# Woven rounds, scores in 64-row halves, a folded query weight and an exponential read from PSUM in a decoder layer

### Which function is being tuned?

```python
# self-attention: qkv = x @ W_qkv, 16 heads of 16, position i sees j with i - 64 < j <= i
scores = einsum('bhsd,bhtd->bhst', q, k) * SCALE + window_mask
out = (softmax(scores) @ v) @ W_out
x = layernorm(x + out)
# cross-attention, one head of 256
query, key, value = x @ Wq + bq, ctx @ Wk + bk, ctx @ Wv + bv
x = layernorm(x + softmax(query @ key.T / 16) @ value)
# experts
gates = sigmoid(x @ expert_sel.T); keep the top 4 of 32
x = layernorm(x + sum_e gate_e * (relu(x @ keys[e]) @ values[e]))
```

### Which lines change?

The rounds are cut into eight half-slots, and the front of batch b+1 is woven into round b. A score call now makes two groups: the heads that lie in rows 0 to 63 go to one bank, those in rows 64 to 127 to another, with alternating matmuls. Wq is multiplied into the context keys once for all batches, and the query bias enters the cross scores through a matmul with ones. VectorE writes the negated maximum, and ScalarE reads the scores from PSUM in four calls with that maximum as bias; the scale of the scores moves into the copy of q. The normed x2 is kept once and copied to its four places later. Only the core of the diff follows; the waits, the bank tables, and the order on the other engines change to match.

```diff
+    HK = P // 2
+    BANK_AT = [0, 1, 2, 0, 1, 2, 0, 2]
+    SINCE = [2, 5, 3, 3, 3, 3, 3, 2]
+    PIECES = 13
...
+        k2w = ctx_room[:, 0:DC * B * LK].rearrange("p (c k) -> p c k", c=DC)
+        k2b = ctx_t
+        ones_f = ctx2_room[:, 0:P]
+        wq_t = spare_t
...
+                elif i == 2 * DC:
+                    pe.wait_ge(weights_in, 16 * (2 + PAIRS))
+                    for k in range(DC):
+                        for c in range(DC):
+                            last = pe.transpose(bank[:, k * D + c * P:k * D + c * P + P], wq_sb[:, c, k * P:k * P + P], ident[:])
...
+                    if i == PIECES - 2 * DC:
+                        pe.wait_ge(ctx_added, 2 * DC + 1)
+                    c, h = (i - PIECES + 2 * DC) // 2, (i - PIECES + 2 * DC) % 2
                     o = bank[:, 0:HB * LK]
                     f = slice(h * HB * LK, (h + 1) * HB * LK)
-                    pe.matmul(o, wk_sb[:, c * P:c * P + P], ctx_t[:, f], start=True, stop=False)
-                    last = pe.matmul(o, wk2_sb[:, c * P:c * P + P], ctx2_t[:, f], start=False, stop=True)
+                    for k in range(DC):
+                        last = pe.matmul(o, wq_t[:, k, c * P:c * P + P], k2t[:, k, f], start=(k == 0), stop=(k == DC - 1))
...
-            def score(b, g):
-                qb, c = g // DC, g % DC
+            def score(b, qb):
+
                 k0, kw = keys_of(qb)
+                g = 2 * qb
                 n = b * NG + g
-                o = bank_s[g % SG]
-                w(pe, sub_done, n - before(g) + 1)
-                pe.matmul(o[:, 0:GP * kw], ident_bf[:], (mask0 if qb == 0 else mask)[:].rearrange("p a j -> p (a j)"),
-                          start=True, stop=False, skip_group_check=True)
-                for a in range(GP):
-                    if g == 0:
-                        pe.wait_ge(qx_in[a], b * 32 + 32)
-                    last = pe.matmul(o[:, a * kw:a * kw + kw], qx[:, c * NQ + qb, 2 * a:2 * a + 2, :].rearrange("p h q -> p (h q)"),
-                                     kt[:, c, k0:k0 + kw], start=False, stop=True, skip_group_check=True)
-                last.then_inc(s_ready, 1)
+                if qb == 0:
+                    pe.wait_ge(freed["k"], b + 1)
+                w(pe, exp_done, n + max(0 - SINCE[g], 1 - SINCE[g + 1]) + 1)
+                banks = [bank_s[BANK_AT[g]], bank_s[BANK_AT[g + 1]]]
+                for o in banks:
+                    pe.matmul(o[:, 0:GP * kw], ident_bf[:], (mask0 if qb == 0 else mask)[:].rearrange("p a j -> p (a j)"),
+                              start=True, stop=False, skip_group_check=True)
+                for c in range(DC):
+                    for i in range(2):
+                        for r in range(2):
+                            a = 2 * r + i
+                            if qb == 0 and c == 0:
+                                pe.wait_ge(qx_in[a], b * 32 + 32)
+                            f, at = slice(HK * r, HK * r + HK), (c * 2 + i) * kw
+                            last = pe.matmul(banks[r][:, at:at + kw], qx[f, c * NQ + qb, 2 * a:2 * a + 2, :].rearrange("p h q -> p (h q)"),
+                                             kt[f, c, k0:k0 + kw], start=False, stop=True, skip_group_check=True)
+                last.then_inc(s_ready, 2)
...
+            def tail_cs(t1):
+
+                bank_free(pe, "cs", t1 + 1)
+                pe.wait_ge(freed["x1t"], t1 + 1)
+                pe.wait_ge(k2b_step, 3)
+                o = job_bank["cs"]
+                for t in range(TB):
+                    pe.matmul(o[:, t * LK:t * LK + LK], ones_f, k2b[:, bass.ds(t1 * LK, LK)], start=True, stop=False)
+                    for k in range(DC):
+                        last = pe.matmul(o[:, t * LK:t * LK + LK], x1t[:, k, t * P:t * P + P],
+                                         k2w[:, k, bass.ds(t1 * LK, LK)], start=False, stop=(k == DC - 1))
+                last.then_inc(done["cs"], 1)
...
+            def round_(b, att, front, tail, late):
+                t1, t2 = b - 1, b - 2
+                first = isinstance(b, int) and b == 0
+                if att:
+                    score(b, 1)
+                    turn_probs(b, 0)
+                if front:
+                    front_xt(b + 1)
+                if tail:
+                    attend(t1, 7)
+
+                if att:
+                    turn_probs(b, 1)
+                if front:
+                    front_q(b + 1)
+                if att:
+                    attend(b, 0)
+                if tail:
+                    tail_at(t1)
+
+                if att:
+                    score(b, 2)
+                    turn_probs(b, 2)
+                    attend(b, 1)
+                if first:
+                    make_context(0)
+                    make_context(1)
+                if tail:
+                    tail_op(t1)
+                if late:
+                    late_x2t(t2)
+
+                if att:
+                    turn_probs(b, 3)
+                if front:
+                    front_k(b + 1)
+                if att:
+                    attend(b, 2)
+                if first:
+                    for i in range(2, 5):
+                        make_context(i)
+                if late:
+                    late_lg(t2)
+
+                if att:
+                    score(b, 3)
+                    turn_probs(b, 4)
+                    attend(b, 3)
+                if first:
+                    for i in range(5, 8):
+                        make_context(i)
+                if tail:
+                    tail_x1t(t1)
+
+                if att:
+                    turn_probs(b, 5)
+                    attend(b, 4)
+                if first:
+                    for i in range(8, 11):
+                        make_context(i)
+                if tail:
+                    tail_cs(t1)
+                if late:
+                    late_rk(t2)
+
+                if front:
+                    score(b + 1, 0)
+                if att:
+                    turn_probs(b, 6)
+                    attend(b, 5)
+                if first:
+                    for i in range(11, PIECES):
+                        make_context(i)
+                if tail:
+                    tail_p2t(t1)
+
+                if att:
+                    turn_probs(b, 7)
+                if front:
+                    if first:
+                        pe.wait_ge(ctx_added, PIECES)
+                    front_v(b + 1)
+                if att:
+                    attend(b, 6)
+                if tail:
+                    tail_co(t1)
...
             def exps(b, g):
-                kw = keys_of(g // DC)[1]
+                kw = keys_of(g // 2)[1]
                 n = b * NG + g
-                act.wait_ge(sub_done, n + 1)
-                act.activation(pb[g % SG][:, 0:GP * kw], pb[g % SG][:, 0:GP * kw], ACT.Exp, scale=DH ** -0.5)\
-                    .then_inc(exp_done, 1)
+                u = BANK_AT[g]
+                act.wait_ge(mx_done, n + 1)
+                w(act, t_done, n - SINCE[g] + 1)
+                for a in range(GP):
+                    f = slice(a * kw, a * kw + kw)
+                    ins = act.activation(pb[u][:, f], bank_s[u][:, f], ACT.Exp, bias=mx[u][:, a:a + 1])
+                ins.then_inc(exp_done, 1)
...
+                act.activation(qt[:].rearrange("p c s -> p (c s)"), job_bank["q"][:, 0:DC * S], ACT.Copy, scale=DH ** -0.5)\
+                    .then_inc(freed["q"], 1)
...
+            def bias_scores():
+
+                dve.wait_ge(weights_in, 16 * (2 + PAIRS))
+                dve.wait_ge(ctx_made, PIECES)
+                dve.wait_ge(ctx_added, PIECES)
+                dve.memset(ones_f, 1.0).then_inc(k2b_step, 1)
+                dve.tensor_scalar(k2b[:], k2t[:, 0, :], bq_sb[:, 0:1], None, ALU.mult).then_inc(k2b_step, 1)
+                dve.wait_ge(k2b_step, 2)
+                dve.scalar_tensor_tensor(out=k2b[:], in0=k2t[:, 1, :], scalar=bq_sb[:, 1:2], in1=k2b[:],
+                                         op0=ALU.mult, op1=ALU.add).then_inc(k2b_step, 1)
...
-                s3 = bank_s[g % SG][:, 0:GP * kw].rearrange("p (a j) -> p a j", a=GP)
+                u = BANK_AT[g]
                 dve.wait_ge(s_ready, n + 1)
-                dve.tensor_reduce(mx[g % SG][:], s3, AX.X, ALU.max).then_inc(mx_done, 1)
-                w(dve, t_done, n - before(g) + 1)
-                dve.wait_ge(mx_done, n + 1)
-                dve.tensor_tensor(out=pb[g % SG][:, 0:GP * kw].rearrange("p (a j) -> p a j", a=GP), in0=s3,
-                                  in1=mx[g % SG][:].unsqueeze(2).broadcast_to([P, GP, kw]), op=ALU.subtract)\
-                    .then_inc(sub_done, 1)
+                dve.tensor_reduce(mx[u][:], bank_s[u][:, 0:GP * kw].rearrange("p (a j) -> p a j", a=GP), AX.X, ALU.max,
+                                  negate=True).then_inc(mx_done, 1)
...
-                if not isinstance(t2, int) or t2 < B - 1:
-
```

(273 more changed lines are left out.)

279 lines of the change are left out of this document (90 added, 189 removed).

### What did one profiled run look like?

How to read it: one execution, slowest core, us unless ns; L and a number is a source line. 1 busy time by engine, 2 the same in 40 slices (tenths; PEclk the granted TensorE clock), 3 DMA queues, 4 the chain that set the end, 5 groups by cost and what they waited for, 6 DMA issues and landing times.

```text
span 527.3 us, 10098 instructions
## 1 busy us (share of the span) xinstructions
PE 422.4 (80%) x2845; PEld 367.3 (70%) x2845; DVE 347.0 (66%) x978; ACT 193.5 (37%) x484; POOL 164.4 (31%) x190
## 2 busy tenths in 40 slices
PE   6899899999999999999999867207998898994000
PEld 5467789898898998988989845207987787873000
DVE  3346276786886877868868844534877677774196
ACT  1013245343442552434425412013655455551025
POOL 6000000005014032050040320550777777777200
PEclk9689999999999999999999866556999999998555
DMA  6520240323504414235034110225566666560594
GB/s 161 134 89 1 49 143 22 99 73 113 159 12 120 140 60 128 82 104 165 3 107 140 41 40 0 81 82 160 157 182 186 186 178 182 175 185 12 211 412 173
DMA packets 60928, 62.59 MB, mean 119 GB/s; under 512 B 16521, under 2 KB 54758, under 8 KB 60907
## 3 DMA queue, kind: packets, MB, share of 16 engines
q1 hardware_dynamic: 53227, 45.46, 30.3%
q0 software_dynamic: 7680, 16.87, 8.9%
HBM read 35.94 MB, written 27.36 MB: 120 GB/s over the span
## 4 chain that ended last, share of the span: by engine, by line
PE 54%; DVE 15%; issue 10%; DMA 9%; POOL 6%; ACT 2%; SPq 2%; POOLq 1%; DVEq 0%; ACTq 0%
PE bank_o L613 9%; PE bank_s L588 9%; PE bank_m L564 8%; PE bank_m L573 6%; PE bank_t L598 4%; POOL parts L505 4%; POOL rows L494 3%; PE bank_m L782 3%; DMA parts<-qx,xs 2%; PE bank_s L762 2%; PE bank_s L583 2%; DVE pb L966 2%; PE bank_m L556 2%; DVE mx L963 2%; PE bank_m L773 2%
## 5 line engine op out<-in xcount | busy, mean ns | idle before, releaser
L494 POOL DMA_INDIRECT rows<-xs,slot x56 | 54.2, 967 | 273.1 <-DVE slot L1119 258.2
L588 PEld LDWEIGHTS bank_s<-kt,qx 128*128 128x128 f32 x512 | 67.9, 197 | 5.0 <-DMA qx<-qt 1.8
L613 PEld LDWEIGHTS bank_o<-vw,pt 128*128 128x128 f32 (+1 forms) x512 | 64.4, 195 | 10.1 <-issue 9.7
L613 PE MATMUL bank_o<-vw,pt 128*128 128x33 f32 (+1 forms) x512 | 66.8, 275 | 4.3 <-DVE att L983 4.3
L588 PE MATMUL bank_s<-kt,qx 128*128 128x128 f32 (+1 forms) x512 | 68.6, 279 | 1.5 <-DMA qx<-qt 1.5
L801 ACT ACTIVATE pb<-pb 128x512 f32<-128x512 f32 (+1 forms) x64 | 36.9, 576 | 52.8 <-DVE pb L966 52.6
L505 POOL DMA_INDIRECT parts<-qx,xs x48 | 47.3, 985 | 14.6 <-issue 11.9
L809 ACT ACTIVATE pt<-bank_t 128x512 f32<-128x512 f32 (+1 forms) x64 | 37.9, 591 | 31.6 <-PE bank_t L598 31.1
L963 DVE TENSOR_REDUCE mx<-bank_s 128x4 f32<-128x512 f32 (+1 forms) x64 | 39.6, 619 | 12.9 <-PE bank_s L588 12.0
L966 DVE TENSOR_TENSOR pb<-bank_s,mx 128x512 f32<-128x512 f32 (+1 forms) x64 | 40.0, 625 | 3.7
L598 PE MATMUL bank_t<-ident,pb 128*128 128x128 f32 (+1 forms) x256 | 39.2, 277 | 0.3 <-ACT pb L801 0.2
(11 more groups left out here) (200 smaller groups left out, 801.1 us busy)
## 6 DMA issues: line engine op xcount, KB each, us to landing
xs<-rows SPq DMA_DIRECT2D x48, 129.0 KB
rows<-pad_rows SPq DMA_DIRECT2D x8, 516.0 KB, 7.5
keys_sb<-in_L_ffn_keys SPq DMA_DIRECT2D x16, 256.0 KB, 4.2
values_sb<-in_L_ffn_values SPq DMA_DIRECT2D x8, 512.0 KB, 6.4
keys_sb<-parts SPq DMA_DIRECT2D x8, 512.0 KB, 6.6
values_sb<-parts SPq DMA_DIRECT2D x8, 512.0 KB, 12.6
xg<-rows SPq DMA_DIRECT2D x24, 129.0 KB
wqkv_sb<-rows SPq DMA_DIRECT2D x24, 129.0 KB, 2.3
```

The source lines that it names most:

```text
L494: pool.indirect_dma_start(rows_dram, bass.IndirectOffsetOnAxis(ap=slot_of(b)[:, n:n + 1], axis=0), xs_of(b)[:, t, k, :], None).then_inc(sc ...
L588: last = pe.matmul(o[:, a * kw:a * kw + kw], qx[:, c * NQ + qb, 2 * a:2 * a + 2, :].rearrange("p h q -> p (h q)"), kt[:, c, k0:k0 + kw], s ...
L613: last = pe.matmul(bank_o[:, a * VC:a * VC + VC], pt[g % 2][0:kw, a * P:a * P + P], vw[0:kw, window, c * GP + a, :], start=True, stop=True)
```

### How long did it take before?

| | us |
|---|---|
| median of 3 runs | 528.77 (527.67 to 529.73) |
| profiled execution: its own time / its span | 529.05 / 527.3 |
| TensorE matmul busy (share of span) | 422.4 (80%) |
| TensorE weight load busy | 367.3 (70%) |
| VectorE busy | 347.0 (66%) |
| ScalarE busy | 193.5 (37%) |
| GpSimd busy | 164.4 (31%) |

### Did it help?

Slower: a run takes 4.4% more time than it did.

The changed kernel takes 550.82 us (median of 9 runs, 547.8 to 554.11) against 528.73 us. The ratio is 1.0438, with a 95% interval of 1.0397 to 1.048: it is slower. The profiled execution spans 548.5 us, 21.2 us more than before.

What follows compares the result with a forecast made beforehand. TensorE was taken to bound the kernel, paced by float32 weight loads. Projection (15 us) and weave (4) saved, less bias row (4) and folding (5), made 10 us; the score's 20 more gave 499 us, range 481 to 517.

Steps and rivals of the forecast that it cites:

- The weave: TensorE's steady rounds: weaving them gives back half of its idle 1.2 us per 40 us, some 4 us in all.
- The case for a slower kernel: Score groups: halves do not overlap, 64 groups each wait 0.61 us on ScalarE; 39 us more, 10 less, about 558; chance 0.08.
- The score in row halves: TensorE's 64 score groups, 67 us: neighbouring matmuls on different row halves overlap, saving 20 us (none to 33).
- The query projection dropped and the row of ones added: TensorE: removing the cross-attention query projection saves about 15 us; the query bias's row of ones adds 4 us in all.
- The folded weight: TensorE: folding the weight adds sixteen instructions of 308 columns and a few transposes, about 5 us.

### Why was the prediction wrong?

The forecast was 499 us, faster with a chance of 0.87; the kernel took 550.82 us against 528.73. The main cause is one wait per round that the weave made, and the clock that fell behind it. In the rounds that route experts, VectorE runs the expert selection of batch b-2 ahead of the fourth normalise, which divides the attention output by its row sums. TensorE stands idle for 3.43 us until that normalise frees the one bank that the next attend writes; the granted clock drops to 0.50 in the gap and is back some 13 us later. With TensorE merely kept busy through the gap, by matmuls whose results nobody uses, the clock stayed at 1.00, a round took 33.13 us instead of 39.56, and the kernel 521.73 us. Of the 21.2 us by which the profiled span grew, 15.7 arose in the rounds, from the first transposes of the attention output to the eighth, and 9.2 ahead of them; 3.8 came off behind.

- **The weave, said to give back half of TensorE's idle 1.2 us per 40 us, some 4 us in all.** This step failed. It asked what the new order could save and never walked VectorE's order against TensorE's. Idle time rose to 3.4 us per 40 us (36.57 us busy). The price of the clock was not in the sum at all: by the run that filled the gap with useless matmuls it is about 6.4 us a round, against 3.43 us for the gap itself, which that run still spends.
- **The case for a slower kernel, given a chance of 0.08.** It was the right side by the wrong mechanism. It had row halves that do not overlap and 64 small waits of TensorE on ScalarE's longer exponential. The halves overlap, and ScalarE took 1.14 us for the four calls of a group, where 1.24 was estimated, and no wait of TensorE on it stands in the rounds that route experts and fetch a next batch. The wait came from VectorE, the engine that had lost work: 24.02 us busy in 40 instead of 31.37.
- **The score in row halves, 20 us.** This term held in size. Two groups with their masks took 2 x 1.21 = 2.42 us from mask to the next transposes before (182.29 to 183.50 for one), and take 1.73 us after (224.27 to 226.00): 0.69 us a call, and by that an estimated 22 us for 32 calls. Most of it comes from alternating: sixteen loads took 0.97 us when the halves alternate and 1.52 us when the same call did one half after the other, and the whole call then took 2.27 us, so alternating brings 0.54 of the 0.69 us. No run tells where the rest comes from. A gap of 0.42 us between the mask and the first half-row load, in either order, takes back part. The Trainium skill, "TensorE: Matmul & The Clock Gate", Part 3, says that a weight load overlaps matmuls in flight only where the row group differs; that the alternating order is the shorter one agrees with it.
- **The query projection dropped and the row of ones added.** As a count of work this stood. In the run that filled the gap, the round less its 3.40 us of useless matmuls is 29.7 us, against 35.31 before. With VectorE's order changed and nothing filled, the one round that kept the full clock took 31.30 us.
- **The folded weight, 5 us.** Right in size: sixteen matmul instructions of 308 columns and four transposes took 5.3 us. But the first transposes of the attention output come 9.2 us later, and the trace does not divide the rest cleanly between the projections now ahead of it and early waits, such as 1.56 us for an exponential.

So the count of work was near and the schedule was not. If the 3.40 us of useless matmuls could be taken from the six rounds that hold them with the clock kept full, 521.7 would become about 501 us; that is an estimate, and no run reached it. Putting the normalise ahead of the expert selection took the long wait away and brought 528.9 us, equal to the kernel before: shorter gaps remained, and the clock still fell in most rounds. Issuing the next batch's first score later as well took 531.66 us. With the gaps that were left filled by useless matmuls the clock was full again, at 524.99 us and 33.60 us a round: the next wait on VectorE came out, 0.96 us, and it and the useless matmuls, some 1.4 us, are only part of the 3.9 us above 29.7. Which order would leave no wait stays open.

### What carries over to other kernels?

When a change weaves stages on one engine, walk the in-order streams of the other engines against it. A long chain that nothing waits for must not stand ahead of a short operation that frees the only bank of the busiest engine. Where TensorE runs at the full clock, price a gap by the gap and by the half clock that may follow, and test the two apart by filling the gap with work that nobody uses.

### What did the runs show of the hardware?

- A gap need not be long for the clock to fall behind it. The kernel before idles 0.78 us once in a round, and 0.31 to 0.42 us some 10 us earlier, and keeps 1.00. With VectorE's order changed and the next score later, gaps of 0.49 and 0.85 us, 0.92 us of work apart, were followed by 0.50; with both filled the clock stayed at 1.00, though a gap of 0.96 us then opened later in the round. The Trainium skill, "TensorE: Matmul & The Clock Gate", "Why this matters for your kernels", warns of long idle gaps between bursts of matmuls; the 3.43 us gap agrees with it, and for the shorter ones the runs decide.
- The length of a gap alone does not tell whether the clock falls. With only VectorE's order changed, gaps of 0.49 and 0.33 us stood beside a clock of 0.51 in one round, and gaps of 0.48 and 0.34 us beside 1.00 in the next. One wait of 1.04 us for the copy of v, at 273 us, was followed by 0.50 in the run that filled the long gap; in the changed kernel the same wait, at 300 us, was not.
- Removing a wait can be worth less than covering it: 528.9 us with the long wait taken away, 521.73 us with the wait kept and TensorE busy through it.
- Float32 weight loads overlap between row halves as well, and the order of issue decides how much: 0.97 us for sixteen when the halves alternate, 1.52 us in turn, where eight over all rows took 1.08 us.
